# Clearing the rows behind each expert's last used one during attention instead of after it

## The diff under test

The 64 clearing transfers are issued in iterations 27 to 34 of the first phase, eight of them at the head of each, before the iteration's image load and stores. Their first rows (`tail_row`) are computed on VectorE once the counts of the 20 scattered pairs are complete (iteration 24), into memory that the first phase doesn't use (`h1_now`). The zeros come from partitions 48 to 63 of `conv_sb`, which hold none of its weights: each transfer reads 16 partitions, three times the same 1,024 zeros in each, where the old one read 1,536 bytes of each of 128 partitions. The wait for all clears stays ahead of the tile loads. The memset of the old zeros is gone.

```diff
@@ -64,6 +64,8 @@
 STORE_AT, FETCH_AT = 18, 20
 TURN_AT = 6
 STORE_LAG = 6
+
+TAILS_AT = SPARSE + 7
 LAG = 3
 
 FILLED, TILED, WEIGHED, ALL_TABLES = 1, 5, 9, 13
@@ -230,7 +232,8 @@
         tile_no_i = outT[:].rearrange("p a n -> p (a n)")[0:EXPERTS, 0:TILES].bitcast(I32)
         row_f = late(1, TILES)
         x_row = late(1, TILES).bitcast(I32)
-        tail_row = late(1, EXPERTS).bitcast(I32)
+        tail_row = h1_now[0:1, 0, 0, 0:EXPERTS].bitcast(I32)
+        nothing = conv_sb[48:64].rearrange("p a b -> p (a b)")
 
         odd_c = sb("odd_c", [EXPERTS, 2])
         sign_w = late(EXPERTS, 128)
@@ -238,7 +241,6 @@
         expert_of = late(1, TILES).bitcast(I32)
         wanted = heads[:, 0:TILES]
         shift_y = sb("shift_y", [T, EXPERTS])
-        nothing = xg[:, 0, :]
         first_slot_i = dead[0][0:T, 640:640 + EXPERTS].bitcast(I32)
         counted = dead[0][0:EXPERTS, 0:640].bitcast(I32)
         y_sb = xT1
@@ -331,6 +333,7 @@
         numbered = sem("numbered")
         tables = sem("tables")
         tails_in = sem("tails_in")
+        tail_ready = sem("tail_ready")
         xg_in = sems("xg_in", XROOM)
         xg_t = sem("xg_t")
         gu_ready = sem("gu_ready")
@@ -499,8 +502,22 @@
                 sp.dma_start(gu_sb[:, n].rearrange("p u f -> p (u f)"), src).then_inc(weights_in, 16)
             sp.dma_start(down_sb[:].rearrange("p u m -> p (u m)"), w_down).then_inc(weights_in, 16)
 
+            def tails(n):
+
+                for e in range(8 * n, 8 * n + 8):
+                    row = sp.value_load(tail_row[0:1, e:e + 1], min_val=0, max_val=EXPERTS * STRIDE - TILE)
+                    sp.dma_start(x_slots[bass.ds(row, TILE)].rearrange("(p a) d -> p (a d)", p=16).rearrange(
+                        "p (r n) -> p r n", r=3), nothing.unsqueeze(1).to_broadcast([16, 3, 1024])).then_inc(tails_in, 16)
+
             def iteration(at):
                 v = at.v
+                if at.i == TAILS_AT:
+                    for q in range(RING):
+                        sp.wait_ge(scattered[q], 24 * 16 * len(range(q, SPARSE, RING)))
+                    sp.wait_ge(tail_ready, 1)
+                    sp.dma_start(y_slots[TILES * TILE:TILES * TILE + 1], nothing[0:1, 0:128]).then_inc(tails_in, 16)
+                if TAILS_AT <= at.i < TAILS_AT + 8:
+                    tails(at.i - TAILS_AT)
                 if at.on(0) and (not at.fixed or at.i + 2 < PAIRS):
                     sp.wait_ge(pack_done, at.nth(0, 7, 8))
                     load_image(at.pair(-2), at.par(0))
@@ -522,14 +539,8 @@
 
             sp.wait_ge(pack_done, 8 * LAST)
             sp.wait_ge(conv_done, LAST)
-            for q in range(RING):
-                sp.wait_ge(scattered[q], 24 * 16 * (SPARSE // RING))
+            sp.wait_ge(tails_in, 16 * EXPERTS + 16)
             sp.wait_ge(tables, ALL_TABLES)
-            for e in range(EXPERTS):
-                row = sp.value_load(tail_row[0:1, e:e + 1], min_val=0, max_val=EXPERTS * STRIDE - TILE)
-                sp.dma_start(x_slots[bass.ds(row, TILE)].rearrange("(p h) d -> p (h d)", h=2), nothing).then_inc(tails_in, 16)
-            sp.dma_start(y_slots[TILES * TILE:TILES * TILE + 1], nothing[0:1, 0:128]).then_inc(tails_in, 16)
-            sp.wait_ge(tails_in, 16 * EXPERTS + 16)
             for n in range(TILES + STORE_LAG):
                 if n < TILES:
                     if n >= XROOM:
@@ -1199,6 +1210,11 @@
                             if at.fixed and at.i - 5 == SPARSE - 1:
                                 dve.wait_ge(counts_ready, v[5])
                                 V.tensor_tensor(taken[:], counts[:], first_slot[:], ALU.subtract).then_inc(taken_ready, 1)
+                                dve.wait_ge(taken_ready, 1)
+                                V.tensor_scalar(fill[:], taken[:], CAPACITY, None, ALU.min).then_inc(taken_ready, 1)
+                                dve.wait_ge(taken_ready, 2)
+                                V.scalar_tensor_tensor(tail_row, fill[0:1], -1.0, first_slot[0:1], ALU.add, ALU.add
+                                                       ).then_inc(tail_ready, 1)
                             dve.wait_ge(summed, at.nth(5, 3, 5))
                             V.reciprocal(rden[:], zsum[:, 2, :]).then_inc(summed, 1)
                         if at.sparse(5):
@@ -1324,13 +1340,10 @@
             first_phase(dve, iteration)
 
 
-            dve.wait_ge(taken_ready, 1)
+            dve.wait_ge(taken_ready, 2)
             dve.wait_ge(conv_done, LAST)
-            V.memset(nothing, 0.0)
-            V.tensor_scalar(fill[:], taken[:], CAPACITY, None, ALU.min)
             V.tensor_reduce(odd_c[:, 0:1], id_sb[0:EXPERTS, 1:EXPERTS:2], AX_X, ALU.add).then_inc(tables, 1)
             dve.wait_ge(tables, FILLED + 1)
-            V.scalar_tensor_tensor(tail_row, fill[0:1], -1.0, first_slot[0:1], ALU.add, ALU.add)
             V.tensor_scalar(odd_c[:, 1:2], odd_c[:, 0:1], 2.0, -1.0, ALU.mult, ALU.add)
             V.tensor_copy(fill_c[:], bank[0:EXPERTS, 0, 0:1]).then_inc(tables, 1)
             dve.wait_ge(tables, FILLED + 2)
```

## The computation

```python
h = _L0_tok_ref(x, ...)                                   # patches, convolution, layer norm
h = jnp.concatenate([cls_tok broadcast, h], axis=1)       # 64 x 197 x 128
h = h + _L0_attn_ref(_layernorm(h), ...)
h = h + _L0_ffn_ref(_layernorm(h), ...)

# _L0_ffn_ref, cut:
topk_p, topk_i = jax.lax.top_k(router_probs, 6)
topk_p = topk_p / (jnp.sum(topk_p, axis=-1, keepdims=True) + 1e-09)
C = max(1, int(N * K * 2.0 / E))                          # rows that an expert takes at most
expert_in = zeros((E, C + 1, D)).at[se, safe_slot].set(x_flat[st])
expert_out = (silu(expert_in @ w_gate.T) * (expert_in @ w_up.T)) @ w_down.T
sparse = segment_sum(gate * expert_out, token)
return shared_out + sparse
```

## Where the time went without the edit

| | |
|---|---|
| time, median of 3 runs | 2597.69 us (2586.55 to 2599.36) |
| the profiled execution's own time | 2608.65 us |
| its span in the profile | 2606.7 us |
| busy: PE, DVE, ACT, POOL | 2291.4 us (88%), 1749.2 us (67%), 1296.5 us (50%), 1113.8 us (43%) |
| mean granted clock of TensorE | 0.939 |
| queue of SyncE's transfers (q1) | 257.28 MB, 40.5% of 16 engines' span |
| clearing transfers, `x_slots<-room` on SyncE | 64 of 192.0 KB |

### One profiled run, no edit

How to read it: one execution, slowest core, us unless ns; L and a number is a source line. 1 busy time by engine, 2 the same in 40 slices (tenths; PEclk the granted TensorE clock), 3 DMA queues, 4 the chain that set the end, 5 groups by cost and what they waited for, 6 DMA issues and landing times.

```text
span 2606.7 us, 52928 instructions
## 1 busy us (share of the span) xinstructions
PE 2291.4 (88%) x14437; PEld 1516.4 (58%) x14437; DVE 1749.2 (67%) x5035; ACT 1296.5 (50%) x2251; POOL 1113.8 (43%) x1222
## 2 busy tenths in 40 slices
PE   2799888999899999871588888889999999999999
PEld 1455555655555666550477777775555555555555
DVE  3678888878888888871255555555666666666654
ACT  5888888877887888530233333332222222222222
POOL 0007677766776300000122212115777777777700
PEclk8899999989998999875799999999999999999999
DMA  9435555545555442003455555555555555556532
GB/s 186 44 57 111 109 106 107 107 98 106 110 111 100 82 54 37 18 25 132 158 168 168 172 167 165 161 161 166 150 158 158 156 153 153 158 150 160 152 114 78
DMA packets 269685, 320.95 MB, mean 123 GB/s; under 512 B 50286, under 2 KB 247878, under 8 KB 269018
## 3 DMA queue, kind: packets, MB, share of 16 engines
q1 hardware_dynamic: 227162, 257.28, 40.5%
q0 software_dynamic: 42240, 60.40, 9.4%
HBM read 211.63 MB, written 106.05 MB: 122 GB/s over the span
## 4 chain that ended last, share of the span: by engine, by line
PE 40%; DMA 5%; SPq 4%; issue 3%; DVE 1%; ACT 1%; DVEq 1%
PE bank L888 11%; PE bank L890 11%; PE bank L868 10%; PE bank L844 5%; DMA room<-x_slots 5%; PE bank L833 1%; PE bank L853 1%; SPq L529 1%; SPq L530 1%; ACT room L1057 1%; DVEq L1374 1%; SPq L537 1%; DVE room L1376 1%; PE bank L912 1%; SPq L543 1%
## 5 line engine op out<-in xcount | busy, mean ns | idle before, releaser
L1466 POOL DMA_INDIRECT x_slots<-rows,index x480 | 478.3, 996 | 367.7 <-issue 302.9
L1521 POOL DMA_INDIRECT room<-y_slots,index x480 | 533.6, 1112 | 195.1 <-issue 175.9
L1069 ACT ACTIVATE room<-bank 128x394 f32<-128x394 f32 x396 | 197.6, 499 | 600.0 <-PE bank L888 582.1
L1392 DVE TENSOR_TENSOR room<-room,bank 128x394 f32<-128x394 f32 x396 | 223.8, 566 | 285.5 <-PE bank L890 283.9
L943 ACT ACTIVATE room<-room 48x784 f32<-48x784 f32 x256 | 393.7, 1538 | 4.8
L1144 DVE TENSOR_REDUCE negm<-bank 99x4 f32<-99x788 f32 x256 | 249.1, 973 | 125.3 <-PE bank L630 124.9
L888 PE MATMUL bank<-x_now,gu_sb 128*128 128x394 f32 x792 | 328.2, 496 | 4.9 <-DMA x_now<-x_keep 4.9
L890 PE MATMUL bank<-x_now,gu_sb 128*128 128x394 f32 x792 | 327.7, 495 | 0.0
L868 PE MATMUL bank<-room,down_sb 128*128 128x394 f32 x792 | 326.4, 494 | 0.0
L1506 POOL COPY room<-gu_sb 128x256 f32 x248 | 99.3, 400 | 492.4 <-PE bank L844 462.4
L844 PE MATMUL bank<-room 128*128 128x256 f32 x992 | 270.1, 395 | 33.0 <-issue 15.4
(11 more groups left out here) (186 smaller groups left out, 3396.8 us busy)
## 6 DMA issues: line engine op xcount, KB each, us to landing
room<-shares SPq DMA_DIRECT2D x768, 98.5 KB
room<-x_slots SPq DMA_DIRECT2D x248, 192.0 KB, 2.5
room<-in_x SPq DMA_DIRECT2D x192, 196.0 KB, 7.6
y_slots<-room SPq DMA_DIRECT2D x248, 128.0 KB, 2.4
x_slots<-room SPq DMA_DIRECT2D x64, 192.0 KB
x_slots<-rows,index POOLq DMA_INDIRECT x480
room<-y_slots,index POOLq DMA_INDIRECT x480
h_keep<-h SPq DMA_DIRECT2D x32, 198.0 KB
```

The lines of the kernel that those rows point to most:

```text
L1392: V.tensor_tensor(dst, src, bank[:, 5 + u % 2, 0:PAIR], ALU.mult).then_inc(gated_done, 1)
L1466: G.indirect_dma_start(x_slots, bass.IndirectOffsetOnAxis(ap=index[at.ring(k)][0:w, j, c:c + 1], axis=0), rows[at.ring(k)][0:w, j, :], Non ...
L1521: G.indirect_dma_start(yg[0:w, c % 2, n % TOPK * 4 + j, :], None, y_slots, bass.IndirectOffsetOnAxis(ap=index_y[c][0:w, j, n % TOPK:n % TO ...
```

## Expected

The prediction took SyncE's issue of 64 clears to bound the pause between attention and tiles, with bandwidth secondary. It summed 2597.7 - 72.8 + about 2 = 2527 us, between 2515 and 2548.

## Measured

The edit saved 2.9% of the run time.

| | before | after |
|---|---|---|
| time, median of 5 runs each | 2599.36 us (2586.55 to 2610.11) | 2523.43 us (2522.07 to 2534.69) |
| ratio | | 0.971 (95% interval 0.9681 to 0.9738) |
| the profiled execution's own time, its span | 2608.65 us, 2606.7 us | 2534.69 us, 2532.9 us |
| mean granted clock of TensorE | 0.939 | 0.948 |

What follows compares the result with a forecast made beforehand.

Steps and rivals of the forecast that it cites:

- The term of 72.8 us: Between attention and expert tiles: first tile load goes out near 1189.7 us instead of 1262.49 us, 72.8 us less.
- Issue sets the pace more than bandwidth does.: In the pause before the tiles, SyncE's 64 issues of 1.10 us set the length; DMA engines 0.47 busy at 167 GB/s.
- 8 x 1.10 = 8.8 us of SyncE issue: During attention, each of eight pairs' iterations takes on eight clears: 8.8 us of SyncE issue and about 1.6 MB.
- some 37 us: DMA engines' time for the whole clearing, 0.47 of 78 us, spread over eight attention iterations.
- The wait of 8.0 us for the features: In attention, SyncE idles 8.0 us per wait (13 waits, 103.4 us), nearly hiding the 8.8 us of clears.
- The charge of 0 to 8 us, about 2, for attention: Allowance for image loads and stores going out late in attention: 0 to 8 us, entered as about 2.
- The way to a slower kernel: If the pause buys TensorE's full clock, the span behind it grows 71 us, to about 2604 us; held unlikely, slower: 0.03.

## Looking back

### Why the prediction was right, and which of its terms missed

The kernel became 75.9 us faster, where about 71 were forecast. The main cause is the pause between attention and the tiles: the time from the finished tables to the first tile load fell from 73.84 to 1.03 us, because SyncE no longer issues the 64 clears there. Moving the clears alone, with the old source, gave a ratio of 0.9728 against 0.971 for the whole change, and the new source alone, in the old place, made the kernel 53.4 us slower. The gain is of the place only, as far as the intervals tell (70.7 us saved with the old source, ratio 0.9675 to 0.9782). The 3 us between 72.8 and 75.9 lie within the interval of the result (68 to 83 us).

- **The term of 72.8 us, for taking the loop of 64 clears off the path.** Right: 73.84 - 1.03 = 72.8 us between the two traces.
- **"Issue sets the pace more than bandwidth does."** Right for the old source. With each clear cut in two, 128 issues for the same bytes, the pause grew by 89.5 us while the rate in it fell from 178 to 79 GB/s and the DMA engines' busy share from 0.49 to 0.33. In the old kernel one clear was a register load of 268 ns, an address step of 152 ns and the transfer instruction of 332 ns; short steps and gaps made up the rest of 1.10 us.
- **"8 x 1.10 = 8.8 us of SyncE issue" for each pair.** This term was mis-sized: it was 13.2 us, 1.65 us for each clear. The price came from the old source, and the change brings its own; the prediction had said that a clear from 16 partitions may take longer and put no number to it. From the 16-partition strip the register load took 805 ns and the transfer instruction 596 ns. In the same way the clearing was to be "some 37 us" of the DMA engines' time; it was 0.62 x 266 - 0.20 x 260 = 113 us. With the old source in the new place it was 0.32 x 261 - 0.20 x 260 = 32 us, and eight clears took 8.4 us, so both estimates would have held for that one.
- **The wait of 8.0 us for the features nearly hides SyncE's work.** This step was wrong about where the room is: it counted one of SyncE's four waits. From the last store ahead of the place of the first clears to the finished tables the old kernel took 259.6 us, and SyncE waited 248 us of them, some 31 us for each of the eight iterations; in the changed kernel's first trace it waited 123 us of 266.2:

```profile
SPq L518 <- DVE h L1295: 128.9, 9, 17.0
SPq L509 <- ACT xT L978: 76.0, 9, 11.7
SPq L512 <- ACT share_sb L984: 35.9, 10, 9.2
SPq L477 <- ACT room L943: 7.1, 3, 2.7
...
SPq L535 <- DVE h L1311: 106.9, 8, 16.8
SPq L529 <- ACT share_sb L995: 9.5, 2, 9.1
SPq L526 <- ACT xT L989: 4.8, 1, 4.8
SPq L480 <- ACT room L954: 1.4, 1, 1.4
```

  (Waits of SyncE's queue, before and then after: total us, times, longest.) The wait for the features alone didn't cover the clears: in the first pair with clears the features were stored 8.4 us later and the images loaded 12.7 us later. It didn't matter, as the changed kernel's trace shows no compute engine waiting for a transfer in that stretch. With twice the clears, 28.6 us of SyncE for each pair, the room was used up: the kernel took 2573.6 us against 2523.4, and ScalarE waited 31.5 us for the store of the shares, which have a single buffer.
- **The charge of 0 to 8 us, about 2, for attention.** In the first trace attention ended 7.5 us later, which looks like the upper end of it. A second profiled execution of the same kernel did the stretch with the clears (the same 259.6 us before, 266.2 in the first trace) in 257.8 us, so the charge is zero within what executions differ by. The 7.5 us went with TensorE's granted clock, 0.83 against 0.86, over equal matmuls; what lowered that clock stays open. In that pair of traces the tile stage gave 8.1 us back, which no term of the prediction has, so that the two cancelled and the span fell by 73.8 us, about the pause alone: that is luck. Across all the traces of these kernels the tile stage took 493 to 512 us, those with the pause lying inside that range (501.5 to 503.3), and what moves it wasn't tried.
- **The way to a slower kernel, that the pause buys TensorE's full clock.** It falls: over the whole tile stage the mean granted clock was 0.98 before and 0.99 after. Without the pause the stage starts at 0.50 and rises within some 10 us, as it did after the pause (0.99 from 8 to 18 us behind the first tile load there, 0.92 here, then 1.00 in both). The first line is of the kernel before, the others are of the changed one, from 2 us ahead of the first tile load (from:to, length, busy us of PE, PEld, DVE, ACT and POOL with instructions, clock, DMA share, GB/s):

```profile
1270.49:1280.49 10.00, 8.28 (x50) 7.26 (x49) 4.84 (x13) 3.72 (x10) 2.00 (x5) 0.99 0.39 109
...
1195.19:1205.19 10.00, 4.83 (x13) 3.42 (x14) 1.41 (x4) 2.82 (x5) 1.59 (x4) 0.50 0.42 121
1205.19:1215.19 10.00, 7.77 (x44) 6.70 (x42) 4.84 (x13) 3.46 (x9) 2.01 (x5) 0.92 0.27 80
1215.19:1225.19 10.00, 8.81 (x53) 7.75 (x53) 4.84 (x13) 4.07 (x11) 2.01 (x5) 1.00 0.59 177
```

From 1205.19 to 1215.19 us TensorE is at its lower level of 1.2 GHz for a part of the time and then stays at 2.4 GHz. The low clock begins in the drain of attention, in both kernels: from 1160 to 1180 us TensorE was busy 8.8 of 20 us before and 11.8 after, at 0.50 in both.

### What to carry to other kernels

A stretch in which every compute engine stands still while one queue issues transfers is worth its whole length, if the transfers' inputs are known earlier and the transfers can go beside work that leaves the issuing engine and the DMA engines idle. Check the room in both: here one dose of 13 us of issue for each pair of 33 us had no cost that repeated, and two doses lengthened the stretch from 259.6 to 300.3 us. When a move also changes the transfer's shape, take the price of the new shape and not the old row, and before explaining a few microseconds of a single trace, run the same kernel again.

### What the runs showed of the hardware

- Reading zeros from 16 partitions (48 to 63) instead of 128 kept the DMA engines busy 0.97 of the time at 102 GB/s, where the wide source ran at 178 GB/s with 0.49 busy. The strip has longer runs, 4,096 bytes against 1,536, and was still slower. By the Trainium skill, SBUF — State Buffer, section "Door 1: the DMA port swizzle", DMA bandwidth follows how many of the 16 ports the partitions reach; it puts partitions 48 to 63 on four of them and gives about 109 GB/s as the asymptote for four. The trace agrees, with 102 GB/s. No other set of 16 partitions was tried.
- With the slow source the issuing engine's own instructions grew. With the wide source SyncE's register load took 268 ns and its transfer instruction 332 ns; with the strip they took 820 and 597 ns in the pause, and 805 and 596 ns in attention (medians). Within one batch of eight the two behave differently: the register loads took 702, 283, 457, 817, 841, 828, 810 and 449 ns, with the DMA engines busy 0.98 around the fifth, while from the second clear on the transfer instructions took 587 to 622 ns. The second clear, the sixth and a stretch between them:

```profile
L508 SPq TENSOR_LOAD <-h_now x1: 283/283/283, 932.8 to 932.8; - x1
L509 SPq DMA_DIRECT2D x_slots<-conv_sb x1: 622/622/622, 933.5 to 933.5; - x1
...
937.00:941.00 4.00, 2.99 (x26) 1.90 (x25) 4.00 (x16) 3.87 (x8) 0.00 (x0) 1.00 0.98 104
...
L508 SPq TENSOR_LOAD <-h_now x1: 828/828/828, 939.5 to 939.5; - x1
L509 SPq DMA_DIRECT2D x_slots<-conv_sb x1: 597/597/597, 940.8 to 940.8; - x1
```

  So the transfer instruction is long with this shape from the start, also where the register load beside it is short, and in this batch only the register load grew as the DMA engines filled. At the end of the 64 clears in the pause it was the other way round: the last six register loads took 269 to 316 ns and the transfer instructions beside them 872 to 1,188 ns. Cutting the wide clear in two changed the transfer instruction too, from 332 to 473 ns, with the DMA engines a third busy. A SyncE timeline can thus show a slow source even where nothing waits for the data.
- From the last store ahead of the first clears to the finished tables the same kernel took 266.2 us at a mean granted clock of 0.83 in one execution and 257.8 us at 0.87 in another.
